# Cross-attention and low-rank feed-forward kernel on eight cores: VectorE's Q steps by pairs of units, ScalarE's copies by turns, new orders

## The diff under test

A Q pair's two PSUM banks become one tensor, and so do the exponentials' four buffers, so that one VectorE instruction covers both units (1024 columns) in q_maximum, q_subtract, q_total and q_inverse. Each raises its semaphore by two. ScalarE's exponentials and GpSimd's multiplications stay one for each unit. k_copy and q_copy move both banks of a turn in one ScalarE instruction. The order of the steps on all four engines is another one.

```diff
--- before.py
+++ after.py
@@ -42,47 +42,43 @@
 
 
 TENSOR_ORDER = ordered("""
-    warm_up0 k_logit0 k_logit1 k_turn0 k_logit2 q_logit0 k_turn1 q_shift0 q_shift1 k_logit3 q_logit1 k_turn2
-    q_shift2 q_shift3 vo_product0 q_logit2 q_turn0 k_logit4 q_shift4 q_shift5 q_turn1 rank_left0 q_logit3 k_turn3
-    k_logit5 m_product0 m_product1 m_product2 m_product3 q_logit4 q_turn2 w_product0 w_product1 g_product0 q_logit5
-    k_turn4 w_product2 w_product3 q_turn3 k_logit6 q_logit6 k_turn5 w_product4 w_product5 w_product6 w_product7
-    q_turn4 k_logit7 q_logit7 k_turn6 w_product8 w_product9 w_product10 w_product11 k_turn7 o_product0 m_product4
-    m_product5 m_product6 m_product7 square_sum0 o_turn0 g_product1 q_turn5 w_product12 w_product13 w_product14
-    w_product15 q_turn6 o_product1 q_turn7 rows0 square_sum1 o_product2 ffn_all0 o_turn1 o_product3 square_sum2
-    ffn_all1 o_turn2 square_sum3 rows1 o_turn3 ffn_all2 ffn_half0 rows2 ffn_half1 ffn_half2 rows3 ffn_half3 ffn_all3
+    warm_up0 k_logit0 k_logit1 k_turn0 k_logit2 q_logit0 k_turn1 k_logit3 q_shift0 q_shift1 vo_product0 q_logit1
+    k_turn2 k_logit4 q_shift2 q_shift3 k_turn3 rank_left0 q_logit2 q_turn0 k_logit5 q_shift4 q_shift5 m_product0
+    m_product1 m_product2 m_product3 q_logit3 q_turn1 g_product0 k_logit6 k_turn4 q_logit4 w_product0 w_product1
+    w_product2 w_product3 q_turn2 k_logit7 q_logit5 k_turn5 w_product4 w_product5 w_product6 q_turn3 q_logit6
+    w_product7 k_turn6 o_product0 q_turn4 w_product8 w_product9 w_product10 w_product11 square_sum0 k_turn7 q_logit7
+    o_turn0 m_product4 m_product5 m_product6 m_product7 q_turn5 w_product12 w_product13 w_product14 w_product15
+    g_product1 rows0 q_turn6 o_product1 q_turn7 square_sum1 o_product2 o_turn1 ffn_all0 o_product3 square_sum2
+    ffn_all1 square_sum3 o_turn2 o_turn3 rows1 ffn_half0 ffn_half1 ffn_all2 rows2 ffn_all3 rows3 ffn_half2 ffn_half3
     ffn_half4 ffn_half5 ffn_half6 ffn_half7
 """)
 SCALAR_ORDER = ordered("""
-    k_exponent0 k_exponent1 k_exponent2 k_copy0 k_copy1 k_exponent3 k_exponent4 k_exponent5 v_sum0 q_exponent0
-    q_exponent1 k_copy2 k_copy3 v_sum1 v_sum2 k_copy4 k_copy5 q_exponent2 q_exponent3 k_exponent6 k_exponent7 v_sum3
-    q_copy0 q_copy1 vr_sum0 q_exponent4 q_exponent5 q_copy2 q_copy3 k_exponent8 k_exponent9 k_copy6 k_copy7 rb_copy0
-    v_centre0 vr_centre0 v_high0 q_exponent6 v_centre1 v_centre2 v_high1 v_centre3 m_copy0 q_exponent7 q_copy4
-    v_high2 q_copy5 v_high3 k_exponent10 q_exponent8 k_exponent11 k_copy8 k_copy9 q_exponent9 w_copy0 q_copy6
-    q_copy7 q_exponent10 q_exponent11 k_exponent12 k_exponent13 k_copy10 k_copy11 w_copy1 q_copy8 q_copy9
-    q_exponent12 q_exponent13 k_copy12 k_exponent14 k_copy13 k_exponent15 w_copy2 q_exponent14 k_copy14 k_copy15
-    o_square0 q_exponent15 o_bias0 m_copy1 q_copy10 q_copy11 w_copy3 q_copy12 q_copy13 o_square1 o_bias1 q_copy14
-    q_copy15 rows_copy0 o_square2 o_bias2 o_bias3 o_square3 rows_copy1 rows_copy2 rows_copy3
+    k_exponent0 k_exponent1 k_exponent2 k_copy0 k_exponent3 k_exponent4 k_exponent5 v_sum0 v_sum1 k_copy1
+    q_exponent0 q_exponent1 k_exponent6 k_exponent7 v_sum2 vr_sum0 k_copy2 q_exponent2 q_exponent3 k_copy3
+    k_exponent8 k_exponent9 v_sum3 vr_centre0 q_copy0 q_exponent4 q_exponent5 v_centre0 v_centre1 v_centre2
+    k_exponent10 k_exponent11 m_copy0 v_high0 v_high1 q_copy1 rb_copy0 v_centre3 v_high2 v_high3 q_exponent6
+    q_exponent7 k_copy4 k_exponent12 k_exponent13 w_copy0 q_copy2 q_exponent8 q_exponent9 k_copy5 k_exponent14
+    q_exponent10 k_exponent15 q_copy3 q_exponent11 w_copy1 k_copy6 o_bias0 q_copy4 q_exponent12 q_exponent13
+    o_square0 k_copy7 w_copy2 m_copy1 q_exponent14 q_copy5 q_exponent15 w_copy3 rows_copy0 q_copy6 o_square1 o_bias1
+    q_copy7 o_square2 o_bias2 o_square3 o_bias3 rows_copy1 rows_copy2 rows_copy3
 """)
 VECTOR_ORDER = ordered("""
-    k_maximum0 k_maximum1 x_stats0 x_moments0 x_variance0 k_maximum2 x_normal0 k_maximum3 k_maximum4 k_maximum5
-    q_maximum0 q_maximum1 rank_scale0 rank_scale1 singular0 gain0 singular1 q_total0 q_total1 k_maximum6 q_maximum2
-    q_maximum3 rank_scale2 q_inverse0 q_inverse1 k_maximum7 singular2 q_total2 q_total3 q_inverse2 vo_scale0
-    q_inverse3 q_maximum4 q_maximum5 vo_scale1 k_maximum8 x_stats1 k_maximum9 q_total4 vr_shift0 x_moments1 v_shift0
-    k_inverse0 q_maximum6 x_variance1 q_maximum7 q_total5 q_inverse4 q_inverse5 rank_low0 gain1 q_subtract6
-    q_subtract7 x_normal1 vr_low0 q_total6 k_maximum10 q_inverse6 q_maximum8 q_maximum9 q_subtract8 q_subtract9
-    q_total7 k_maximum11 q_inverse7 q_maximum10 q_maximum11 q_subtract10 q_subtract11 q_total8 w_low0 q_total9
-    q_inverse8 k_maximum12 k_maximum13 q_inverse9 q_maximum12 q_maximum13 q_subtract12 g_normal0 q_subtract13 w_low1
-    q_total10 k_maximum14 q_total11 q_inverse10 q_maximum14 k_maximum15 q_total12 q_subtract14 q_inverse11
-    k_inverse1 q_maximum15 q_total13 q_inverse12 w_low2 q_total14 q_inverse13 q_inverse14 q_subtract15 ssq_clamp0
-    q_total15 g_normal1 q_inverse15 o_normal0 w_low3 x1_add0 ssq_clamp1 x1_low0 x1_stats0 o_normal1 x1_moments0
-    x1_add1 x1_variance0 ssq_clamp2 x1_low1 ssq_clamp3 o_normal2 x1_add2 x1_stats1 o_normal3 x1_add3 x1_stats2
-    x1_low2 x1_low3 x1_stats3 x1_moments1 x1_variance1 y_sum0 y_sum1 y_sum2
+    k_maximum0 k_maximum1 x_stats0 x_moments0 k_maximum2 x_variance0 k_maximum3 gain0 x_normal0 rank_scale0
+    k_maximum4 k_maximum5 q_maximum0 rank_scale1 rank_scale2 singular0 singular1 singular2 k_maximum6 k_maximum7
+    q_total0 q_maximum1 q_inverse0 vo_scale0 vo_scale1 vr_shift0 k_maximum8 k_maximum9 q_total1 q_maximum2 x_stats1
+    x_moments1 q_inverse1 v_shift0 vr_low0 x_variance1 k_maximum10 q_total2 k_maximum11 q_inverse2 k_inverse0
+    x_normal1 q_maximum3 q_subtract3 rank_low0 k_maximum12 k_maximum13 q_maximum4 q_total3 q_inverse3 q_subtract4
+    w_low0 k_maximum14 q_maximum5 q_subtract5 gain1 k_maximum15 q_total4 q_inverse4 g_normal0 q_total5 k_inverse1
+    w_low1 q_maximum6 q_subtract6 q_total6 ssq_clamp0 o_normal0 q_inverse5 q_inverse6 w_low2 q_maximum7 q_subtract7
+    x1_add0 q_total7 q_inverse7 g_normal1 x1_stats0 w_low3 x1_moments0 x1_variance0 x1_low0 ssq_clamp1 o_normal1
+    x1_add1 ssq_clamp2 x1_low1 ssq_clamp3 o_normal2 x1_add2 o_normal3 x1_add3 x1_low2 x1_stats1 x1_stats2 x1_stats3
+    x1_moments1 x1_variance1 x1_low3 y_sum0 y_sum1 y_sum2
 """)
 POOL_ORDER = ordered("""
-    x_rstd0 u_high0 u_low0 q_norm0 q_norm1 q_norm2 q_norm3 u_high1 u_high2 u_high3 u_low1 u_low2 u_low3 x_rstd1
-    q_norm4 q_norm5 v_low0 v_low1 q_norm6 v_low2 v_low3 q_norm7 q_norm8 q_norm9 q_norm10 q_norm11 q_norm12 q_norm13
-    norm_pow0 x1_high0 q_norm14 q_norm15 norm_pow1 x1_bias0 x1_high1 x1_rstd0 norm_pow2 norm_pow3 x1_bias1 x1_high2
-    x1_high3 x1_bias2 x1_bias3 x1_rstd1
+    x_rstd0 u_high0 u_high1 u_low0 u_high2 u_high3 u_low1 q_norm0 q_norm1 u_low2 u_low3 q_norm2 x_rstd1 q_norm3
+    q_norm4 q_norm5 v_low0 v_low1 v_low2 v_low3 q_norm6 q_norm7 q_norm8 q_norm9 norm_pow0 q_norm10 q_norm11 q_norm12
+    q_norm13 q_norm14 q_norm15 x1_high0 x1_bias0 norm_pow1 x1_rstd0 x1_high1 norm_pow2 norm_pow3 x1_high2 x1_high3
+    x1_bias1 x1_bias2 x1_bias3 x1_rstd1
 """)
 WARM_UPS = 6
 
@@ -134,7 +130,8 @@
             return es.enter_context(nc.psum_tensor(name, [P, BANK], F32))
 
         ps_kl = [bank("ps_kl0"), bank("ps_kl1")]
-        ps_q = [bank("ps_q0"), bank("ps_q1")]
+        ps_q_all = es.enter_context(nc.psum_tensor("ps_q", [P, 2, BANK], F32))
+        ps_q = [ps_q_all[:, h, :] for h in range(2)]
         ps_t = es.enter_context(nc.psum_tensor("ps_t", [P, 2, BANK], F32))
         ps_m = bank("ps_m")
         ps_w = bank("ps_w")
@@ -191,7 +188,8 @@
         x1, x1b = [ekT[:, 1, p, :] for p in range(PAIRS)], [ekT[:, 1, PAIRS + p, :] for p in range(PAIRS)]
         neg_max_f = sb("neg_max_f", [P, UNITS, HEADS])
         neg_max_r = sb("neg_max_r", [P, UNITS, HEADS], F32R)
-        eq = [sb(f"eq{i}", [P, HEADS, DH]) for i in range(EQ_BUFS)]
+        eq_all = sb("eq_all", [P, EQ_BUFS, HEADS, DH])
+        eq = [eq_all[:, i, :, :] for i in range(EQ_BUFS)]
         sum_q = sb("sum_q", [P, UNITS, HEADS])
         rec_q = sb("rec_q", [P, UNITS, HEADS])
         qn = [sb(f"qn{i}", [P, HEADS, DH]) for i in range(QN_BUFS)]
@@ -246,7 +244,7 @@
 
         def turns_copied(eng, count):
 
-            wait(eng, turned_out, 2 * count)
+            wait(eng, turned_out, count)
 
         def turns_until(name, u):
 
@@ -262,6 +260,13 @@
 
         def heads(ap):
             return ap.rearrange("p (h d) -> p h d", h=HEADS)
+
+        def of_pair(tile, w):
+
+            return tile[:, 2 * w % EQ_BUFS:2 * w % EQ_BUFS + 2, :, :]
+
+        def heads_of_pair(ap):
+            return ap.rearrange("p v (h d) -> p v h d", h=HEADS)
 
         def columns(n):
             return len(tail_part(n)[2]) * P
@@ -327,7 +332,7 @@
 
                 pool.wait_ge(q_rec, v + 1)
                 wait(pool, q_tr, (v - QN_BUFS) // 2 + 1)
```

(85 more changed lines are left out.)

## The program it belongs to

```python
def xattn(q, k, v, Wq, Wk, Wv, Wo, bo, g):        # k = v = ctx; q = layernorm(x)
    qh = einsum('bcn,oc->bon', q, Wq).reshape(b, 8, 64, n)      # n = 512
    kh = einsum('bcn,oc->bon', k, Wk).reshape(b, 8, 64, n)
    vh = einsum('bcn,oc->bon', v, Wv).reshape(b, 8, 64, n)
    qh = softmax(qh, axis=-2) * 64 ** -0.5        # over the 64 rows of a head
    kh = softmax(kh, axis=-1)                     # over the 512 positions
    context = einsum('bhdn,bhen->bhde', kh, vh)
    out = einsum('bhde,bhdn->bhen', context, qh).reshape(b, 512, n)
    out = einsum('bcn,oc->bon', out, Wo) + bo
    return out / max(norm(out, axis=1), 1e-12) * g * sqrt(64)

def ffn(x, ...):
    W = (U_top * relu(S_top * alpha + beta)) @ Vh_top + (U_tail * S_tail) @ Vh_tail \
        + (U_tail_r * S_tail_r * relu(D)) @ R @ Vh_tail_r
    return einsum('bsi,oi->bso', x, W) + bias

x = x + xattn(layernorm(x), ctx, ctx, ...)        # x: 32 x 64 x 512
x = x + ffn(layernorm(x), ...)
```

## The kernel as it stood

| what | value |
|---|---|
| time, median of 3 runs | 89.63 us (89.41 to 91.45) |
| the profiled execution: its own time, its span on the slowest core | 89.59 us, 87.7 us |
| busy share: TensorE, VectorE, ScalarE, GpSimd | 84%, 70%, 62%, 49% |
| chain that ended last: TensorE, issue, VectorE, ScalarE, GpSimd | 65%, 12%, 9%, 6%, 4% |
| VectorE busy from 20 to 30, 30 to 40, 40 to 50, 50 to 60 us | 9.49, 9.89, 8.40, 9.13 us |
| TensorE busy from 40 to 50, 50 to 60, 60 to 65, 65 to 70 us | 10.00, 10.00, 5.00, 5.00 us |
| first W product starts (TensorE, L540) | 37.34 us |
| TensorE's longest wait: q_logit4 (L452) for x_normal1 (L723) | 2.43 us, until 35.12 us |
| VectorE's sum of one Q unit (L770), mean; reciprocal (L774), mean | 679 ns, 191 ns |
| ScalarE's two copies of a turn, one behind the other (L648) | 1.08 us |
| GpSimd's U_lo, qn, V_lo (L359, L330, L351), mean or one | 1.27, 1.05, 1.28 us |
| GpSimd from 29.52 us: two qn, then V_lo from 31.53 us | 2.06 us, 1.29 us |
| the gain operation (L794) on core 1 (slowest), on core 5 | 2811 ns, 316 ns |

### Its profile

One profiled execution on the slowest core, in us unless ns is written; L12 is line 12 of the kernel. 1 busy time (PEld: TensorE's weight loads), 2 busy tenths in 40 slices (PEclk: granted clock), 3 DMA queues, 4 the chain that ended last, 5 costly groups with the idle time before them and its releaser, 6 DMA issues.

```text
span 87.7 us, 2129 instructions; the slowest of 8 cores (85.5 to 87.7 us)
## 1 busy us (share of the span) xinstructions
PE 74.1 (84%) x614; PEld 45.7 (52%) x614; DVE 61.5 (70%) x136; ACT 54.7 (62%) x119; POOL 43.1 (49%) x55
## 2 busy tenths in 40 slices
PE   1975588874997990999999999999999999998960
PEld 1621433441544320675757758733278767786950
DVE  3029777999998999994899979991026050776880
ACT  0008899997699916999689699672523176731200
POOL 4400200089999990489406304373016960899820
PEclk9999999999999999659999999999999999999998
DMA  0899899999400000000000000000000000000006
GB/s 10 225 213 219 168 348 206 259 331 318 170 9 0 0 0 0 7 4 0 0 0 0 0 11 0 4 0 0 0 0 7 0 0 0 7 0 0 0 14 225
DMA packets 3114, 6.04 MB, mean 69 GB/s; under 512 B 472, under 2 KB 984, under 8 KB 3104
## 3 DMA queue, kind: packets, MB, share of 16 engines
q1 hardware_dynamic: 3104, 5.92, 24.7%
HBM read 5.40 MB, written 0.52 MB: 67 GB/s over the span
## 4 chain that ended last, share of the span: by engine, by line
PE 65%; issue 12%; DVE 9%; ACT 6%; POOL 4%; DVEq 1%; ACTq 0%; POOLq 0%
PE ps_t L471 6%; PE ps_q L452 6%; PE ps_w L540 6%; PE ps_kl L400 5%; PE ps_m L487 4%; PE ps_w L546 4%; PE ps_w L543 4%; PE ps_kl L487 4%; PE ps_m L428 4%; ACT ek L619 4%; PE ps_t L603 3%; PE ps_t L413 3%; PE ps_m L439 2%; POOL qn L330 2%; DVE eq L758 1%
## 5 line engine op out<-in xcount | busy, mean ns | idle before, releaser
L330 POOL TENSOR_TENSOR qn<-eq,rec_q 128x512 f32<-128x512 f32 x16 | 16.5, 1046 | 11.2 <-DVE rec_q L774 11.2
L740 DVE TENSOR_REDUCE neg_max_k<-ps_kl 128x1 f32<-128x512 f32 x14 | 9.2, 676 | 5.1 <-PE ps_kl L400 5.0
L452 PE MATMUL ps_q<-wq_sb,x_sb 64*128 64x512 f32 x32 | 9.0, 637 | 2.8 <-DVE x_sb L723 2.4
L648 ACT ACTIVATE qT<-ps_t 128x512 f32<-128x512 f32 x16 | 8.8, 595 | 4.0 <-PE ps_t L471 3.8
L770 DVE TENSOR_REDUCE sum_q<-eq 128x8 f32<-128x512 f32 x16 | 10.7, 679 | 0.4 <-ACT eq L638 0.3
L619 ACT ACTIVATE ek<-ps_kl,neg_max_k 128x512 f32<-128x512 f32 x14 | 9.6, 698 | 0.1
L627 ACT ACTIVATE ekT<-ps_t 128x512 f32<-128x512 f32 x16 | 8.8, 607 | 1.2 <-PE ps_t L413 1.0
L337 POOL TENSOR_TENSOR rnorm<-ssq_c,minus_half 128x2 f32<-128x2 f32 (+2 forms) x4 | 4.4, 1120 | 8.9 <-DVE ssq_c L851 8.9
L413 PEld LDWEIGHTS ps_t<-ident,ek 64*128 64x128 f32 x128 | 5.1, 138 | 6.7 <-issue 6.3
L400 PE MATMUL ps_kl<-c_sb,wk_sb 64*128 64x512 f32 x28 | 7.9, 639 | 0.5 <-ACT ek L619 0.5
L752 DVE TENSOR_REDUCE neg_max_f<-ps_q 128x8 f32<-128x512 f32 x10 | 6.4, 666 | 1.9 <-PE ps_q L452 1.9
(11 more groups left out here) (131 smaller groups left out, 158.3 us busy)
## 6 DMA issues: line engine op xcount, KB each, us to landing
v_sb<-v_t SPq DMA_DIRECT2D x2, 512.0 KB, 8.4
u_sb<-u_t SPq DMA_DIRECT2D x2, 512.0 KB, 11.9
c_sb<-c_pair SPq DMA_DIRECT2D x2, 256.0 KB, 7.4
x_sb<-x_pair SPq DMA_DIRECT2D x2, 256.0 KB, 8.0
ctxT<-ctx_t SPq DMA_DIRECT2D x2, 256.0 KB, 10.3
xT<-x_t SPq DMA_DIRECT2D x2, 256.0 KB, 11.3
wq_sb<-wq SPq DMA_DIRECT2D x1, 256.0 KB, 4.5
vo_sb<-vo_w SPq DMA_DIRECT2D x1, 256.0 KB, 5.5
```

What stands on the lines that cost most here:

```text
L330: pool.tensor_tensor(qn[v % QN_BUFS][:], eq[v % EQ_BUFS][:], rec_q[:, v, :].unsqueeze(2).to_broadcast([P, HEADS, DH]), ALU.mult).then_inc( ...
L452: last = pe.matmul(ps_q[h][:], xh[r, p, j * P:(j + 1) * P], wq_sb[r, :], start=True, stop=True)
L740: dve.tensor_reduce(neg_max_k[:, k:k + 1], k_bank(k // 2, h)[:], AX.X, ALU.max, negate=True).then_inc(k_max, 1)
```

## Timing with the edit

The edit cost 3.2% of the run time.

The changed kernel takes 92.16 us (median of 4 runs, 91.84 to 92.65) against 89.52 us for the kernel before in the same comparison: a ratio of 1.032, 95% interval 1.024 to 1.040. It is slower.

The account below looks back on a forecast made before the run. TensorE was taken to work back to back for about 40 us from the first W product (37.3 us), waiting before it. Gains of 3 to 4.5 us, less about 1.5, gave net 2.2: 87.4 us, 8 in 10 between 85.0 and 90.0.

Parts of the forecast that it names:

- the new orders: Step orders on the engines: gain operation later, x normalised earlier, work moved ahead of the first W product; 3 to 4.5 us together.
- longer chains: Exponentials wait for both units' subtraction, reciprocals for both sums, and fewer W products stand late as filler: about 1.5 us back.
- The risk I named: vr_low on VectorE waits 3.5 us through two U_lo and one qn of GpSimd, gain operation stalls again: about 91.6 us.
- The stall I wanted to gain back: VectorE's one-column gain operation, 2.8 us, read as shut out of SBUF by GpSimd, within TensorE's 2.4 us wait for normalised x.
- The fourth pair's subtraction: On VectorE, over at 34.15 us before; forecast to end 2 to 3 us sooner, despite two more key maxima ahead.
- The work moved ahead of the first W product: On TensorE, k_logit6, k_turn4 and g_product0 move ahead, q_turn2 behind: 1.8 us less left behind the first W product.
- The value of a pair: Fixed part saved by fused VectorE operations, about 0.07 us each: about 2.7 us over 21 pairs and eight reciprocals.

## Review

### Why the prediction was wrong

I forecast 87.4 us, between 85.0 and 90.0, and thought a kernel faster by over 2% the likeliest; it took 92.16 us against 89.52 us. The step that failed is the one on the new orders: they were to bring 3 to 4.5 us, less 1.5 us for longer chains, and the sum had no term for a step that comes ahead of its load.

**The main cause of the measured loss is a step that the prediction did not look at.** ScalarE's new order has vr_sum0, which reads vr, a loaded tensor, ahead of the copy that TensorE's next turn waits for. On five of eight cores the load came 1.0 to 2.5 us after ScalarE was there; on the slowest core TensorE then stood 2.81 us and ran the next four groups, at half the clock, in 6.2 us instead of the 3.5 us of a core that did not wait. With that step put two copies and two exponentials later (and VectorE's step that reads its result later too) the kernel took 88.85 us. With the order of all compute engines untouched and only the load issued earlier it took 89.11 us. With the new orders and no pair at all it was slow again, 92.65 us, and 89.89 us with the step later there too. So the place of one step against one load costs 2.8 to 3.3 us. I had followed VectorE's and TensorE's orders step by step and ScalarE's only for its copies, and compared no first use of a load with the time at which it lands. The trace of before held the warning: on one core (3) ScalarE already waited 0.6 us for that same load, at 23.7 us, and in the new order the step is due about 3 us earlier:

```profile
23.71 0.63 ACT L662 ACTIVATE vr_r<-vr_sb 68x512 fp32r<-68x512 f32 x1 [0.63 <-DMA vr_sb<-vr]
```

**The risk I named was real but small.** I gave as the strongest way to a slower kernel that vr_low, an operation on SBUF alone, would be held up by GpSimd for 3.5 us, with the gain operation stalled once more. It took 1.61 us instead of 0.74 us, 0.9 us more, beside one multiplication of GpSimd and not behind three operations, and the gain operation took 0.15 us. The 91.6 us that I named for this case lies near the measured 92.16 us by luck: the kernel with vr_sum0 later has the same slow vr_low (1.49 to 1.61 us) and takes 88.85 us. Nor does 91.6 follow from its terms: 2.8 us for vr_low and 2.4 us for a gain operation stalled again would add up to 92.6.

**The stall I wanted to gain back was on one core only.** The forecast took 2.4 us from a gain operation of 2.81 us on the slowest core. On the other seven it took 0.31 to 0.32 us, and their spans were only 0.5 to 2.2 us shorter. They also came to it later: it ended at 32.83 us on the slowest core and at 31.4 to 32.9 us on the others. So removing the stall could not make the kernel 2.4 us faster. Without the wait for vr, the first W product starts at 36.0 to 38.6 us, no earlier than before (36.0 to 37.5 us). The fourth pair's subtraction was to end 2 to 3 us sooner. It ended at 32.7 to 34.2 us on the eight cores before and at 34.2 to 36.7 us in the kernel with vr_sum0 later, so later, not sooner: two key maxima, the second normalisation and a slower vr_low now stand ahead of it.

What made core 1 the slowest before was TensorE's clock behind its 2.43 us wait for the normalised x. The same work, from the start of q_logit4, which had waited, to the start of g_product0, took 4.66 us there at a granted clock of 0.63. It took 3.14 us at 1.00 on core 0, where the wait was 1.35 us (kernel before, core 1, then core 0; the granted clock is the third figure from the end):

```profile
35.12:39.78 4.66, 4.66 (x26) 3.11 (x26) 4.63 (x10) 4.66 (x9) 3.00 (x3) 0.63 0.02 5
```

```profile
35.54:38.68 3.14, 3.14 (x27) 2.07 (x27) 3.11 (x7) 3.14 (x7) 2.32 (x2) 1.00 0.03 8
```

**The work moved ahead of the first W product gave less than its length.** I subtracted 1.8 us. From the first W product to the end of the span it is 48.8 to 49.0 us after. Before, it is 49.5 to 49.6 us on six cores, and 50.4 and 50.8 us on the two whose first W products ran at the lower clock. So the typical gain is about 0.7 us. TensorE's busy time there fell by 0.7 us as well (46.15 to 45.46 us on core 0), so the other 1.1 us did not go into waits; where it went was not isolated. As the first W product did not start earlier, these 0.7 us are all that the change brought on a typical core. The forecast had also added wrongly here: 2 to 3 us and 1.8 us make 3.8 to 4.8, not 3 to 4.5.

**The value of a pair was right in sign and too large.** I expected 2.7 us less on VectorE: 1.5 us from 21 pairs of longer operations and the rest from eight pairs of reciprocals. In the same order, pairs take 1.8 us less busy time than single steps (27.5 against 29.3 us on one core): 1.3 us in the longer operations, near the forecast, and 0.5 us in the reciprocals. The idle time of the subtractions and reciprocals, which the second single step had covered, grows by 1.4 us, and that of the sums by 0.7 us. In the time of the whole kernel the fused steps of VectorE and ScalarE together were worth 1.0 us (88.85 against 89.89 us). With the orders of before, the same pairs cost 6.9 us (95.81 against 88.95 us). What was right: two banks copied at once take 1.02 us, forecast 1.05.

Put together: without the late load the change is worth 0.4 us, ratio 0.996 with an interval of 0.992 to 1.000, so hardly clear of nothing, and not the 2.2 us that I forecast.

### What to carry to other kernels

When an order changes, list for each engine the first reader of every load, with the time at which it is now due and the time at which the load lands on the slowest core; a step with no hurry of its own, put ahead of one that another engine waits for, stalls both. Read a stall on all cores before a gain is booked on it. Fusing two instructions saves their fixed part and also removes the filler that hid the first one's latency, and it needs its buffers together, so the pair has to be priced with both.

### What the runs showed of the hardware

A wait of TensorE can cost more than its length: after 2.81 us of standing still, four groups took 6.2 instead of 3.5 us, at a granted clock of 0.50. A shorter wait did not: on core 3 of the same execution, after 1.35 us, the same four groups took 0.71, 1.07, 1.13 and 0.66 us.

Two small VectorE operations with two inputs in SBUF ended when a GpSimd operation ended. Before, the gain operation (1 column) began at 30.02 us and took 2.81 us, to 32.83 us. GpSimd ran two multiplications and a V_lo without a gap, and V_lo ended at 32.82 us; the gain operation did not come in between them. In the kernel with vr_sum0 later, a four-column operation behaves alike; VectorE and then GpSimd of core 1:

```profile
26.05 1.00 DVE L806 SCALAR_TENSOR_TENSOR v_off<-v_total,cols_sb 128x4 f32<-128x4 f32 x1
```

```profile
24.52 2.50 POOL L364 TENSOR_TENSOR U_lo<-u_sb,U_hi 128x512 fp32r<-128x512 f32 x2
```

It ends at 27.05 us, GpSimd's at 27.02 us, and in the kernel after it took 0.16 us with GpSimd idle (core 2, 32.55 us). The Trainium skill, page "SBUF — State Buffer", section "SBUF: two separate sides", has VectorE operations with two SBUF inputs and GpSimd operations exclude each other for a whole instruction; these rows agree. A longer one, vr_low of the kernel after (core 2), took 1.61 us against 0.74 us before, although it began 0.03 us ahead of GpSimd's multiplication:

```profile
32.74 1.61 DVE L818 SCALAR_TENSOR_TENSOR vr_r<-vr_sb,vr_sum,vr_r 4x512 fp32r<-4x512 f32 x1
```

```profile
32.77 1.04 POOL L335 TENSOR_TENSOR qn<-eq_all,rec_q 128x512 f32<-128x512 f32 x1 [4.15 <-DVE rec_q L765]
```
